# Routed expert tiles added into two sums in turn, with all shared tiles ahead of them, in a one-core attention and mixture-of-experts kernel

### Which function is being tuned?

```python
def expert_ffn(x, wg, wu, wd):
    h = jax.nn.silu(x @ wg) * (x @ wu) / SCALING          # 512 -> 256
    return h @ wd                                         # 256 -> 512

def moe(x, sh_gate, sh_up, sh_down, r_gate, r_up, r_down, router_w, router_b):
    shared = expert_ffn(x, sh_gate, sh_up, sh_down)
    probs = jax.nn.sigmoid(x @ router_w + router_b)
    scores, idx = jax.lax.top_k(probs, TOPK)              # TOPK = 2
    scores = scores / jnp.sum(scores, axis=-1, keepdims=True)
    w = jnp.sum(jax.nn.one_hot(idx, NR, dtype=x.dtype) * scores[..., None], axis=-2)
    combined = jnp.zeros_like(x)
    for e in range(NR):                                   # NR = 7
        combined = combined + w[..., e:e + 1] * expert_ffn(x, r_gate[e], r_up[e], r_down[e])
    return shared + combined

h = x + attention(...)
out = h + moe(rmsnorm(h, ln2_w), ...)                     # then x + out
```

### What does the change do?

A second array `acc2_s` in DRAM is cleared during the first batch. Routed tiles with an odd number, but for the last, are added to it, the others to `acc_s`; a scatter waits for the last but one, not for the last. At the end both sums are loaded to SBUF, joined by VectorE and stored. All 16 shared tiles come ahead of the 38 routed ones. The steps of routing are cut into nine pieces, each behind one shared tile, the tables in eight chunks of four token tiles. SyncE issues the loads of the experts, earlier; VectorE splits two of the seven experts. Rows are turned two tiles ahead and not three, between the turn of `h` and the second half of gate and up.

```diff
+ROUTED = range(NSHARED, NTILES)
+def to_second(r):
+    return r % 2 and r < NROUTED - 1
...
-EXPERT_ORDER = (0, 1, 3, 2, 4, 5, 6)
+EXPERT_ORDER = (1, 3, 2, 4, 5, 6, 0)
+BY_POOL, BY_DVE = EXPERT_ORDER[:5], EXPERT_ORDER[5:]
...
@@ block.sync @@
+            def clear_second(a, b):
+                to = acc2_s.rearrange("(t p) n -> p t n", p=P)[:, a:b]
+                sp.dma_start(to, oh[:, 0, :].bitcast(F32).unsqueeze(1).broadcast_to([P, b - a, D])).then_inc(spare_set, 16)
...
+                    if k == 0 and m in (6, 14, 30):
+                        clear_second(*{6: (0, 6), 14: (6, 12), 30: (12, 17)}[m])
...
+            sk.wait_full(sp, NSTEPS - 1)
+            load_expert(1)
             for i in range(2, 4):
                 load_rows(i)
+            load_expert(0)
+            ring.wait_full(sp, ("out", LAST, NT - 1))
+            load_expert(3)
             store_acc(LAST)
+            load_expert(2)
+            store_x2(LAST)
...
+                if s == 1:
+                    sp.wait_ge(acc_st, 16 * B)
+                    load_expert(4)
+                if s == 3:
+                    sp.wait_ge(lg_ok, B)
+                    load_expert(5)
+                if s == 4:
+                    load_expert(6)
+            last2 = max(r for r in range(NROUTED) if to_second(r))
+            sp.wait_ge(y_added[1], 16 * (last2 // 2 + 1))
+            sp.wait_ge(y_mm, NSHARED)
+            for b in range(B - 1):
+                sp.dma_start(sum2[:, b], by_batch(acc2_s)[b]).then_inc(sum2_ld, 16)
+            sp.wait_ge(y_mm, NTILES)
+            sp.dma_start(sum2[:, B - 1], by_batch(acc2_s)[B - 1]).then_inc(sum2_ld, 16)
             for q in range(2):
-                sp.wait_ge(y_st[q], 16 * (NSHARED // 2))
-            sp.wait_ge(out_st, 16 * EARLY // NT)
+                sp.wait_ge(y_added[q], 16 * (NROUTED // 2))
+            for b in range(B):
+                sp.dma_start(sum1[:, b], by_batch(acc_s)[b]).then_inc(sum_ld[b], 16)
+            for b in range(B):
+                sp.wait_ge(summed, NT * (b + 1))
+                sp.dma_start(out_d[b].rearrange("(t p) n -> p t n", p=P), sum1[:, b]).then_inc(out_st, 16)
+            sp.wait_ge(out_st, 16 * B)
...
@@ block.tensor @@
             for s in range(NTILES):
                 if s + 1 < NTILES:
                     gate_up(s + 1, 0)
                 turn_h(s)
+                if s + 2 < NTILES:
+                    tile_turn(s + 2)
...
+                routing(s)
                 if s + 1 < NTILES:
                     gate_up(s + 1, 1)
-                if s + 3 < NTILES:
-                    tile_turn(s + 3)
                 down(s)
-                routing(s)
...
@@ block.gpsimd, scatter @@
-                else:
-                    pool.wait_ge(y_added[(r - 1) % 2], 16 * ((r - 1) // 2 + 1))
-                nc.gpsimd.indirect_dma_start(acc_s[:, :], bass.IndirectOffsetOnAxis(ap=row_of[:, r:r + 1], axis=0),
+                if r >= 2:
+                    pool.wait_ge(y_added[r % 2], 16 * (r // 2))
+                if r % 2 and not to_second(r):
+                    pool.wait_ge(y_added[0], 16 * (r // 2 + 1))
+                nc.gpsimd.indirect_dma_start((acc2_s if to_second(r) else acc_s)[:, :],
+                                             bass.IndirectOffsetOnAxis(ap=row_of[:, r:r + 1], axis=0),
                                              yb[:, i % 2, :], None, compute_op=ALU.add).then_inc(y_added[r % 2], 16)
...
+            split_expert(3, 0)
+            pool.wait_ge(g_step, STEP_FIRST)
+            split_expert(3, 1)
+            pool.wait_ge(g_step, STEP_COUNTED)
+            split_expert(3, 2)
+            split_expert(2, 0)
...
@@ block.vector @@
+                if s == CHOOSE_SLOT:
+                    choose_first()
+                if s == CHOOSE_SLOT + 1:
+                    choose_second()
                 if s == COUNT_SLOT:
-                    place_slots()
-                    assert fill_tables(0) == STEP_TABLE[0]
-                if s == TABLE_SLOT[0]:
-                    experts_of_tiles()
-                    assert fill_tables(1) == STEP_TABLE[1]
-                if s == TABLE_SLOT[1]:
+                    weigh_and_place()
+                if s == COUNT_SLOT + 1:
+                    slots_and_experts()
+                if TABLE_SLOT <= s < TABLE_SLOT + B:
+                    fill_table(2 * (s - TABLE_SLOT))
+                    fill_table(2 * (s - TABLE_SLOT) + 1)
+                if s == READ_SLOT:
                     read_tables()
...
+            dve.wait_ge(sum2_ld, 16 * B)
+            for b in range(B):
+                dve.wait_ge(sum_ld[b], 16)
+                for t in range(NT):
+                    V.tensor_tensor(sum1[:, b, t, :], sum1[:, b, t, :], sum2[:, b, t, :], ALU.add).then_inc(summed, 1)
```

More of the change, by code:

```diff
@@ L344, in build @@
         assert rest.where <= last_.where <= SBUF_END
[L347 to L353, removed]
+        work = Strip(last_.where - ew_size * 2 * NR)
+        onehot = at("row_onehot", work.where, [P, 2, NT, P])
         top = work("top", [P, 2, B * NT, NE])
+        prob, tied = work("router_probs", [P, B * NT, NE]), work("router_ties", [P, B * NT, NE])
+        slot_e = work("slot_by_expert", [P, B * NT, NE])
         counts = [work(f"counts{i}", [P, 8 + B * NT, NE]) for i in range(3)]
+        hit, load = work("tile_hit", [P, NT, NROUTED]), work("tile_payload", [P, 2, NT, 2, NROUTED])
         spare1 = work("spare_plus_1", [P, 1])
@@ L399, in build @@
         es_ld, es_hi, es_lo = (sem(f"shared_{x}") for x in ("loaded", "hi", "lo"))
-        er_ld = [sem(f"experts_loaded{i}") for i in range(2)]
-        er_hi, er_lo = (sem(f"expert_{x}") for x in ("hi", "lo"))
+        er_ld = [sem(f"expert{e}_loaded") for e in range(NR)]
+        er_hi, er_lo, er_lo2 = (sem(f"expert_{x}") for x in ("hi", "lo_by_pool", "lo_by_dve"))
         xg_ld, acc_ld, y_st = ([sem(f"tile_{x}{i}") for i in range(2)] for x in ("rows_loaded", "acc_loaded", "stored"))
@@ L408, in build, with step_chunk @@
         g_exp, g_step, g_mm_r = sem("router_exp"), sem("router_steps"), sem("router_products")
-        routed, out_st = sem("slots_ready"), sem("early_rows_copied")
-        out_rows = out_d.rearrange("b s d -> (b s) d")
+        routed, out_st = sem("slots_ready"), sem("output_stored")
+        sum2_ld, sum_ld = sem("second_sums_loaded"), [sem(f"sums_loaded{b}") for b in range(B)]
+        summed = sem("sums_added")
         XB, GB, HB, YB = (4, 5), (2, 3), 6, 7
[L413 to L416, removed]
+        X2_SLOT, ROUTER_SLOT, CHOOSE_SLOT, COUNT_SLOT, TABLE_SLOT, READ_SLOT = 1, 2, 3, 5, 7, 11
+        STEP_CONST, STEP_FIRST, STEP_COUNTED, STEP_SLOTS, STEP_EXPERTS, STEP_CHUNK = 10, 18, 28, 38, 53, 8
+        HI_SLOT = ((0, 1, 0), (0, 1, 1), (1, 1, 2), (2, 3, 0), (2, 3, 1), (3, 3, 2), (3, 2, 0), (4, 2, 1), (4, 2, 2),
+                   (5, 4, 0), (5, 4, 1), (6, 4, 2), (6, 5, 0), (7, 5, 1), (7, 5, 2), (8, 6, 0), (8, 6, 1), (9, 6, 2),
+                   (12, 0, 0), (12, 0, 1), (13, 0, 2))
+        CHUNKS = 2 * B
+        def step_chunk(n):
+            return STEP_EXPERTS + (n + 1) * NT
         CONSTANTS, MEMORY = 8, 4
@@ L602, in _ @@
                 load_acc(i)
+            sk.wait_full(sp, NSTEPS - 1)
+            load_expert(1)
             for i in range(2, 4):
                 load_rows(i)
+            load_expert(0)
+            ring.wait_full(sp, ("out", LAST, NT - 1))
+            load_expert(3)
             store_acc(LAST)
-            for s in range(EARLY):
-                if s + 4 < EARLY:
+            load_expert(2)
+            store_x2(LAST)
+            for s in range(NSHARED):
+                if s + 4 < NSHARED:
+                    if s + 4 == 3 * NT:
+                        sp.wait_ge(x2_st, 16 * B)
@@ L608, in _ @@
                     load_rows(s + 4)
-                if 2 <= s + 1 < EARLY:
+                if 2 <= s + 1 < NSHARED:
+                    if s + 1 == 3 * NT:
+                        sp.wait_ge(acc_st, 16 * B)
                     load_acc(s + 1)
                 store(s)
[L612 to L622, removed]
[L623 to L625 removed]
+                if s == 1:
+                    sp.wait_ge(acc_st, 16 * B)
+                    load_expert(4)
[4 more added lines that the diff above has]
+                    load_expert(6)
@@ L746, in beside @@
                     turn(key, lambda t: res[:, t, c * P:(c + 1) * P])
+                elif kind == "upto":
+                    ring.wait_free(pe, key)
+                    bank = ring.bank(key)
+                    nc.tensor.matmul(psum[:, bank, 0:P], ones[:, :], below[:, :], start=True, stop=True)
+                    ring.filled(nc.tensor.matmul(psum[:, bank, P:P + 1], below[:, :], ones[:, 0:1], start=True, stop=True), key)
                 elif kind == "router":
@@ L873, in gate_up @@
                         pe.wait_ge(es_lo, NC + NI)
-                    if i == EARLY:
-                        pe.wait_ge(er_lo, 3 * NR)
```

(134 more changed lines are left out.)

202 lines of the change are left out of this document (112 added, 90 removed).

### What did one profiled run look like?

The page is one execution under the profiler, slowest core; times in us unless marked ns, Lnnn a source line. Parts: engine busy times, 40 slices in busy tenths (PEclk is TensorE's granted clock), DMA queues, the critical chain, the costliest instruction groups (busy, mean ns, idle before and its releaser), DMA issues.

```text
span 1412.3 us, 18946 instructions
## 1 busy us (share of the span) xinstructions
PE 1233.5 (87%) x6347; PEld 876.0 (62%) x6347; DVE 729.9 (52%) x1530; ACT 566.4 (40%) x1232; POOL 305.9 (22%) x248
## 2 busy tenths in 40 slices
PE   5848989999999899999899899999686669898996
PEld 4724645665665465587686677666465557676774
DVE  4336485477555764654653754654345724343432
ACT  3215364445435554643643544444425122222221
POOL 3312222101200310010111002001226253444430
PEclk9968999999999999999999999999988779999998
DMA  6063233134214522522742642642646134545555
GB/s 226 1 179 105 69 129 118 50 108 150 75 45 135 175 86 80 182 89 91 227 142 73 202 127 76 202 156 91 230 163 219 52 119 83 97 90 91 96 101 169
DMA packets 83950, 172.93 MB, mean 122 GB/s; under 512 B 12608, under 2 KB 23264, under 8 KB 82272
## 3 DMA queue, kind: packets, MB, share of 16 engines
q1 hardware_dynamic: 65952, 137.63, 30.6%
q0 software_dynamic: 8512, 19.93, 7.8%
q10 hardware_dynamic: 9392, 14.16, 2.9%
HBM read 110.59 MB, written 63.96 MB: 124 GB/s over the span
## 4 chain that ended last, share of the span: by engine, by line
PE 61%; DMA 15%; DVE 9%; issue 6%; ACT 5%; POOL 2%; SPq 1%; ACTq 0%; POOLq 0%; DVEq 0%
PE psum L812 12%; DMA acc_s<-tile_y,row_of_slot 10%; PE psum L634 8%; PE psum L635 7%; PE psum L636 7%; PE psum L796 6%; PE psum L772 6%; PE psum L643 4%; DVE nmax L1495 2%; PE psum L723 1%; ACT probs L1101 1%; DMA tile_rows<-x_s,row_of_slot 1%; DMA stack<-max_rows 1%; PE psum L822 1%; PE psum L799 1%
## 5 line engine op out<-in xcount | busy, mean ns | idle before, releaser
L1495 DVE TENSOR_REDUCE nmax<-psum 128x1 f32<-128x512 f32 (+3 forms) x512 | 290.1, 583 | 123.6 <-PE psum L772 87.6
L1101 ACT ACTIVATE probs<-psum 128x512 f32<-128x512 f32 (+3 forms) x512 | 256.1, 516 | 242.8 <-PE psum L799 128.1
L796 PE MATMUL psum<-stack 97*128 97x512 f32 (+3 forms) x512 | 203.9, 399 | 29.7 <-ACT probs L1101 18.9
L772 PE MATMUL psum<-stack 96*128 96x512 f32 (+3 forms) x512 | 210.6, 416 | 7.0 <-DMA stack<-split_s 7.0
L812 PE MATMUL psum<-probs,vals 128*33 128x512 f32 (+3 forms) x1024 | 210.4, 533 | 0.0
L796 PEld LDWEIGHTS psum<-stack 97*128 97x128 f32 x512 | 99.2, 194 | 51.9 <-ACT probs L1101 28.0
L772 PEld LDWEIGHTS psum<-stack 96*128 96x128 f32 x512 | 100.6, 197 | 40.5 <-issue 29.0
L812 PEld LDWEIGHTS psum<-probs,vals 128*33 128x33 f32 x1024 | 49.6, 112 | 99.4 <-issue 69.1
L634 PE MATMUL psum<-w_hi,xh 128*128 128x512 f32 (+1 forms) x256 | 95.7, 374 | 7.3 <-POOL xl L1216 5.6
L635 PE MATMUL psum<-w_hi,xl 128*128 128x512 f32 (+1 forms) x256 | 94.1, 368 | 0.0
L636 PE MATMUL psum<-w_lo,xh 128*128 128x512 f32 (+1 forms) x256 | 94.1, 367 | 0.0
(11 more groups left out here) (231 smaller groups left out, 2459.5 us busy)
## 6 DMA issues: line engine op xcount, KB each, us to landing
stack<-split_s SPq DMA_DIRECT2D x384, 128.0 KB, 3.1
split_s<-split SPq DMA_DIRECT2D x64, 512.0 KB, 2.8
xt<-in_x_dram SPq DMA_DIRECT2D x4, 1024.0 KB, 5.7
x_s<-yt SPq DMA_DIRECT2D x4, 1024.0 KB, 5.0
xt<-x_s SPq DMA_DIRECT2D x4, 1024.0 KB, 4.9
yt<-in_x_dram SPq DMA_DIRECT2D x4, 1024.0 KB, 5.4
res<-x_s SPq DMA_DIRECT2D x4, 1024.0 KB, 10.0
acc_s<-yt SPq DMA_DIRECT2D x4, 1024.0 KB, 6.3
```

Of the source, the lines that this page charges most:

```text
L772: last = nc.tensor.matmul(psum[:, bank, 0:n], st[:, 0, t * P:(t + 1) * P], st[:, 1, 0:n], start=True, stop=not causal)
L796: last = nc.tensor.matmul(psum[:, bank, lo:S], st[:, 1, t * P:(t + 1) * P], st[:, 0, lo:S], start=True, stop=not causal)
L1101: sk.cleared(nc.scalar.activation(probs[:, M % NX, lo:S], psum[:, sk.bank(M), lo:S], ACT.Exp, scale=SCALE), M)
L1495: sq.cleared(V.tensor_reduce(nmax[:, M // STEPS_P % 2, c:c + 1], psum[:, sq.bank(M), 0:n], AX.X, ALU.max, negate=True), M)
```

### What were the times without the change?

| what | us |
|---|---|
| median of 3 runs (lowest to highest) | 1403.38 (1400.11 to 1404.61) |
| the profiled execution, own time | 1413.99 |
| its span | 1412.3 |
| output of shared tiles 0, 1, 2, 3, 4 and 5 (VectorE) | 1045.3, 1056.3, 1068.3, 1076.2, 1083.6, 1103.4 |
| VectorE from the first to the last step of choosing experts | 1084.2 to 1099.9 |
| 1100.0 to 1149.5: TensorE busy, granted clock | 42.7 of 49.5, 0.80 |
| 1200.0 to 1250.0: TensorE busy, granted clock, DMA busy | 44.0 of 50.0, 1.00, 0.52 |
| 32 table products on TensorE, first and second pass | 3.75, 6.74 |
| gather of a routed tile, issue to landing, median | 4.2 |
| scatter of a routed tile, issue to landing, median | 4.8 |
| three copies of 1 MB from `acc_s` to the output, median | 8.4 |

### What was expected?

It took scatters, each waiting for the one before, to bound the routed tiles, not TensorE. Last routed output 34 us earlier, tail 11 more, clearing 2 more: -21 us, from 1403.4 to 1382 us, range 1366 to 1400.

### Faster or slower?

New time over old: 0.970, so faster.

The changed kernel takes 1360.1 us (median of 4 runs, 1358.88 to 1371.7) against 1404.0 us before (median of 4, 1400.11 to 1411.94): ratio 0.970, 95% interval 0.963 to 0.977, 43.9 us less. The forecast was 1382 us, 1366 to 1400.

What follows compares the result with a forecast made beforehand.

Steps and rivals of the forecast that it cites:

- a tile costs TensorE 5.04 us, I expect 5.1, 19 us saved: In the 38 routed tiles: with two sums, spacing falls from 5.62 to 5.1 us a tile, 19 us saved.
- the first routed output comes some 15 us earlier: Ahead of the routed tiles: the first routed output comes at about 1157 instead of 1172.3 us.
- 10 us less for the stop in front of the routed tiles: Before the routed tiles: early loads and splits remove TensorE's 11.1 us standstill until experts are split, 10 us.
- 22 more for the four tiles: Ahead of the routed tiles: twelve shared tiles become sixteen, at 5 to 5.8 us, some 22 us more.
- 25 less for the routing: Ahead of the routed tiles: routing in pieces VectorE fits beside a tile, not one block, gives back about 25 us.
- the tail grows by 11 us: After the last routed output: last two scatters 11 us, then loads, adds and stores 32; tail 43 us, 11 more.
- clearing the second sum costs 2 us: Early in the kernel: clearing the second sum adds perhaps 2 us.
- The way to the other side: Routed tiles stay 5.6 us apart, shared stretch's clock near 0.8, only the longer tail left: about 1417 us; slower 0.06.

### Why the forecast had the direction right and half of the size

The main cause of the measured 43.9 us is the pace of the 38 routed tiles. Before, each scatter into the one sum waited for the one before, and outputs were 5.62 us apart; now they are 4.71 us apart, 33.8 us in all. With the chain of scatters put back alone the kernel took 1399.4 instead of 1360.1 us (31 us by the ratio to the kernel before), and 29.6 us of it lay in this stretch; with two sums alone in the kernel before the stretch shrank by 25.0 us. The way to it: in one chain a scatter lands 4.8 us after its issue and the next is issued 0.8 us later, 5.6 us a tile; freed of that, TensorE sets the pace with 4.77 us a tile. The rest is 18.5 us ahead of the first routed output, and the tail takes 8.3 us back.

- Step "a tile costs TensorE 5.04 us, I expect 5.1, 19 us saved": the mechanism was right, the size was not, and this is the step that failed. I took the idle time that the timeline shows in front of the turn of rows (1.54 us) from the distance of two turns (6.58 us). The idle time starts at the modelled end of the last product, 0.40 us long, but the next one would have started 0.23 us after its start; so 0.17 us more belonged to the wait, and a turn after a pause took 0.66 instead of 0.60 us. The run with two sums alone showed 4.82 us a tile, which the first routed outputs of the kernel before show too, and the kernel after 4.77. The term was 33.8 us and not 19 (2.3 us of it because the last two outputs have no products of a next tile ahead of them any more and are 4.36 and 2.89 us behind the ones before): 14.8 of the 22.9 us between the forecast gain of 21 us and the measured 43.9 us.
- What that term rests on was not seen. The rows are now turned two tiles ahead instead of three. With two sums in the kernel before and the turn at its new place but three tiles ahead, gathers came late, TensorE waited 16.4 us for them in 160 us, and the kernel took 1403.0 us. The forecast took it for granted that gathers would keep up.
- Step "the first routed output comes some 15 us earlier": it came 18.5 us earlier, counted from the end of the attention heads, with four shared tiles more in front of it. The forecast's own terms, 10 us less for the stop in front of the routed tiles, 22 more for the four tiles and 25 less for the routing, make 13 and not 15. Two of them were near and off in opposite ways: the stop shrank by 6.9 us, from 11.1 to 4.2, and shared tiles without side work are 4.8 to 5.1 us apart, some 20 us for four. By the difference some 32 us are left for the routing and all else (an estimate).
- The forecast gave the routing's share to pieces that fit beside a tile. With the same steps in longer blocks this stretch was 20.4 us longer (13 us by the ratio), but in that run splits of GpSimd also fell beside VectorE's steps, so what the length alone costs is open. What the forecast missed is shown: the waits that keep GpSimd from splitting weights while VectorE routes. Without them the stretch was 19.6 us longer (12 to 13 us by the ratio). Either run is back at 160.7 or 161.5 us, near the 159.6 us of the kernel before, but with four shared tiles more in it, so some 20 us of the gain stay with either undone (an estimate from the distance of shared tiles). In both TensorE's granted clock between 1060 and 1140 us was lower as well, 0.83 and 0.79 instead of 0.96, and its waits explain only 11.9 and 8.5 us.
- The Trainium skill, "SBUF — State Buffer", section "SBUF: two separate sides", says that a VectorE operation in a two-port mode, or one with two SBUF inputs beside a GpSimd operation that reads SBUF, needs a pair of ports that it shares with GpSimd, and that the second to start waits for the whole of the first. The traces agree: steps with two inputs took 1.06 to 2.31 us beside a split and 0.27 us without one, each ending 0.1 to 0.2 us after the end of a split, a cast with one input took 2.26 us instead of 0.17, and a reduction took 0.27 us either way.
- Step "the tail grows by 11 us": it grew by 8.3 us, to 40.2 us. That this came near is in part luck, as two errors went against each other. The last two scatters took 9.20 and 7.28 us, one after the other, beside the loads of the second sum, and the last landed 15.6 us after the last routed output and not 11 us. Loading, adding and storing then took 24.6 us and not 32, as 8.4 MB moved at 302 to 366 GB/s, more than the 300 that I had counted with.
- Step "clearing the second sum costs 2 us": no cost was found; with the clears and two sums alone the heads ended at 1007.3 us, in the kernel before at 1012.75 us, and executions differ by that much.
- The way to the other side, that two scatters in flight do not overlap and the clock stays near 0.8, did not come: spacing 4.71 us, granted clock 1.00 in the routed tiles and 0.96 ahead of them. Whether two scatters overlap was hardly put to the test, as each lands after 4.7 us, about when the next is issued; the 5.6 us of before were 4.8 us of landing and 0.8 us until the next issue, and the forecast had not taken them apart. Its price for that way, 1417 us, also left out the 12 us that the four more tiles cost over the shorter stop once the routing's 25 us are given back; with them it is 1428 us.

How much of the front stretch comes from the early loads of the experts by SyncE was not tried alone.

### What carries over to other kernels?

When a chain of read-modify-write DMAs sets the pace, a second accumulator frees it, but the new pace is that of the next limit: here TensorE with 4.77 us a tile where the gathered rows were used a tile later, and the gather with 5.46 us where they were not. So check the wait for the gather first. The Trainium skill, "DMA: Bandwidth & Descriptors", section "Rules for kernel authors", says that an accumulating DMA beside another access of the same bytes can lose data and that the earlier one's semaphore must be waited for; no run here shows such a loss, and two separate sums keep to that rule, as scatters into the same sum still wait for each other. To find the pace under a wait, count the starts of instructions in an undisturbed stretch rather than subtract the idle time. And when side work is cut into pieces, look at what GpSimd does beside each piece: steps of 0.3 us took 2.3 us beside a split.

### What did the runs show of the hardware that I had not expected?

- Small gaps of TensorE went with a lower clock: with waits of 0.85 instead of 0.42 us in front of the table products, and no turn of rows ahead of them, the same three tiles of 122 instructions ran at a granted clock of 0.83 instead of 1.00, and took 30.6 instead of 24.4 us. These are single executions, and the gap was not changed alone.
- A scatter of 128 rows that adds to DRAM lands 4.7 us after its issue (median), with 0.8 us to the next issue when one waits for the other, and takes 9.20 us beside three loads of 1 MB.
- A step of VectorE of 0.27 to 0.32 us can take up to 2.35 us beside a split of GpSimd; a cast of 8 columns, 0.17 us alone, took 2.26 us.
- The heads, nearly the same code, ended between 1002.6 and 1012.75 us in the eight profiled executions; differences of stretches are safe only when counted from a common point.
